# Pooling moved behind the key copies, merged latent-key copies, and an earlier output tail

## The edit

Three edits. In phase A the pooling goes behind the key and latent-query copies; its matmuls now wait for it there. The latent-key matmuls go ahead of the latent-value ones and write into four banks of psA, so that two strided copies replace eight. In phase B the tail of a pair's second tile is emitted ahead of the normalisation of tile 2p+2.

```diff
@@ key, latent-query and gate matmuls; copies
-                ve0k = ve.n + 1
+                ve0k = ve.n
...
-            pool_mark = [0]
...
             @block.vector
             def _(v, T=T, slot=slot):
-                for c in range(NCH):
-                    v.tensor_reduce(
-                        stat6[:, 0:8],
-                        V(o_XF + c * TILE, TILE).rearrange("p (s w) -> p s w", w=POOL),
-                        axis=AX, op=ALU.add)
-                    v.drain()
-                    v.tensor_scalar(V(o_XPOOL + c * NL + T * 8, 8),
-                                    stat6[:, 0:8], 1.0 / POOL, None, ALU.mult)
-                    v.drain()
-                pool_mark[0] = I(ve, v.drain())
                 for oc in range(NCH):
                     v.wait_ge(te.h, te_v[("k", oc)])
...
+                for c in range(NCH):
+                    (the same pooling loop)
+                I(ve, v.drain())
             kg_evac = ve.n
@@ latent keys and values
             def _(t, T=T):
-                t.wait_ge(ve.h, pool_mark[0])
+                t.wait_ge(ve.h, kg_evac)
                 t.wait_ge(sc.h, sc_gate[QC - 1])
+                for oc in range(4):
+                    reg = psA[:, oc * 512:oc * 512 + 8]
+                    (the latent-key matmuls)
                 (the latent-value matmuls)
-                for oc in range(4):
-                    reg = psC[:, 96 + oc * 8:96 + oc * 8 + 8]
-                    (the latent-key matmuls)
...
                 v.wait_ge(te.h, te_v[("gk", 3)])
-                for oc in range(4):
-                    (two tensor_scalar of 64x8, a drain after each)
+                gkd = ar_t.ap()[0:64, o_GKF:o_GKF + 8 * NL].rearrange(
+                    "p (a b n) -> p a b n", b=2, n=NL)
+                gks = psA.ap()[:, 0:2048].rearrange("p (o n) -> p o n", n=512)
+                v.tensor_scalar(gkd[:, :, 0, T * 8:T * 8 + 8],
+                                gks[0:64, :, 0:8], ISQ, None, ALU.mult)
+                v.drain()
+                v.tensor_scalar(gkd[:, :, 1, T * 8:T * 8 + 8],
+                                gks[64:128, :, 0:8], ISQ, None, ALU.mult)
+                I(ve, v.drain())
+                v.wait_ge(te.h, te_v[("gv2",)])
                 v.wait_ge(dgv[par].h, dgv[par].n)
@@ end of a pair in phase B
+            b_tail(Bst)
             if 2 * pair + 2 < nbt_total:
                 emit_ln2(2 * pair + 2)
                 emit_h0(2 * pair + 2)
-            b_tail(Bst)
             if 2 * pair + 3 < nbt_total:
                 emit_x2load(2 * pair + 3)
                 emit_ln2(2 * pair + 3)
                 emit_h0(2 * pair + 3)
```

More of the change, by code:

```diff
@@ L518, in _ @@
                     I(ve, v.drain())
+                for c in range(NCH):
+                    v.tensor_reduce(
+                        stat6[:, 0:8],
+                        V(o_XF + c * TILE, TILE).rearrange("p (s w) -> p s w", w=POOL),
+                        axis=AX, op=ALU.add)
+                    v.drain()
+                    v.tensor_scalar(V(o_XPOOL + c * NL + T * 8, 8),
+                                    stat6[:, 0:8], 1.0 / POOL, None, ALU.mult)
+                    v.drain()
+                I(ve, v.drain())
             kg_evac = ve.n
@@ L553, in _ @@
             def _(t, T=T):
-                t.wait_ge(ve.h, pool_mark[0])
+                t.wait_ge(ve.h, kg_evac)
                 t.wait_ge(sc.h, sc_gate[QC - 1])
+                for oc in range(4):
+                    reg = psA[:, oc * 512:oc * 512 + 8]
+                    for c in range(NCH):
+                        mm = t.matmul(reg, wv_(o_wgk + c * 512 + oc * 128, 128),
+                                      V(o_XPOOL + c * NL + T * 8, 8),
+                                      start=(c == 0), stop=(c == NCH - 1))
+                    te_v[("gk", oc)] = I(te, mm)
                 for og in range(2):
```

## The program it belongs to

```python
x = x + attn(layernorm(x), ...)      # phase A of the kernel
x = x + ffn(layernorm(x), ...)       # phase B of the kernel

# attn: local window attention plus 64 "latent" keys and values per sequence
Q, K, V = x @ wq, x @ wk, x @ wv
GQ = x @ wgq
GK = pool_to_latents(x @ wgk)        # mean over 32 positions
GV = pool_to_latents(x @ wgv)
lp  = softmax(mask(GQ @ GK.T / 8))
rem = (lp @ GV) @ r_out_w
out = sigmoid(gate_l) * local + sigmoid(gate_r) * rem
return out @ w_out

# ffn: three blocks, h starts as x
for blk in range(3):
    y = gelu(layernorm(qlora_linear(h, i0)))
    h = qlora_linear(y, i1) + h
```

## Where the time went without the edit

| | before |
|---|---|
| time, median of 3 runs | 4035.64 us (4029.91 to 4058.01) |
| profiled execution, its own time | 4068.22 us |
| span of its slowest core | 4066.6 us (8 cores: 4016.8 to 4066.6) |
| TensorE matmuls busy | 2479.1 us (61%) |
| DVE busy | 1860.6 us (46%) |
| ScalarE (ACT) busy | 1122.3 us (28%) |
| granted TensorE clock | 0.741 to 0.759 of full speed |

### Profiler output for the unedited kernel

One profiled execution on the slowest core, in us unless ns is written; L12 is line 12 of the kernel. 1 busy time (PEld: TensorE's weight loads), 2 busy tenths in 40 slices (PEclk: granted clock), 3 DMA queues, 4 the chain that ended last, 5 costly groups with the idle time before them and its releaser, 6 DMA issues.

```text
span 4066.6 us, 55688 instructions; the slowest of 8 cores (4016.8 to 4066.6 us)
## 1 busy us (share of the span) xinstructions
PE 2479.1 (61%) x19201; PEld 1576.3 (39%) x19216; DVE 1860.6 (46%) x3815; ACT 1122.3 (28%) x1873; POOL 88.4 (2%) x142
## 2 busy tenths in 40 slices
PE   0566666656666666556337758576674847758575
PEld 0344444334444443344104435343442524435343
DVE  0455554445455544444234445444453544435444
ACT  0122233332222233332463313132232322313232
POOL 1000000000000000000110000000000000000000
PEclk9777776667776767667558878777786868878788
DMA  9011111111212111113230010201101010010101
GB/s 140 14 29 33 33 24 29 35 30 30 34 30 31 33 26 29 35 30 37 65 108 3 16 37 1 52 1 26 27 6 47 1 48 5 17 37 1 47 1 32
DMA packets 259700, 128.08 MB, mean 31 GB/s; under 512 B 229232, under 2 KB 233504, under 8 KB 259424
## 3 DMA queue, kind: packets, MB, share of 16 engines
q1 hardware_dynamic: 224512, 62.94, 8.7%
q0 software_dynamic: 34912, 61.57, 7.2%
HBM read 61.99 MB, written 25.17 MB: 21 GB/s over the span
## 4 chain that ended last, share of the span: by engine, by line
PE 43%; DVE 24%; ACT 10%; issue 10%; DMA 6%; another core or an unknown queue 2%; DVEq 2%; SPq 1%; ACTq 1%; POOLq 0%; POOL 0%
PE psA L1292 8%; PE psA L1476 5%; PE psB L1476 5%; DMA arena<-arena 3%; DVE arena L1419 2%; DVE arena L1413 2%; PE psA L778 2%; PE psA L386 2%; PE psB L909 2%; DVE arena L1399 2%; PE psA L1298 2%; ACT arena L1433 2%; PE psC L1448 2%; ACT L1380 2%
## 5 line engine op out<-in xcount | busy, mean ns | idle before, releaser
L1292 PE MATMUL psA<-arena,wbig 128*128 128x256 bf16 x3072 | 494.2, 315 | 52.8 <-DVEq L1321 52.8
L1292 PEld LDWEIGHTS psA<-arena,wbig 128*128 128x128 bf16 x3072 | 307.0, 110 | 180.9 <-issue 92.5
L778 PE MATMUL psA<-arena 64*128 64x128 bf16 (+1 forms) x960 | 202.7, 342 | 192.4 <-ACT arena L807 122.5
L1318 DVE TENSOR_SCALAR arena<-psA,biasS 128x256 bf16<-128x256 f32 x384 | 185.8, 484 | 256.7 <-PE psA L1298 208.0
L824 DVE TENSOR_TENSOR arena<-arena,mlocS 128x256 bf16<-128x256 bf16 x480 | 140.4, 292 | 219.2 <-ACT arena L807 104.2
L549 ACT ACT_TABLE_LOAD x16 | 20.5, 1283 | 755.7 <-PE psC L477 755.7
L1476 PE MATMUL psA<-arena,wbig 128*128 128x256 bf16 x1536 | 227.4, 298 | 0.0
L386 PE MATMUL psA<-wbig,arena 128*128 128x512 bf16 x497 | 137.0, 439 | 134.7 <-DMA arena<-arena 122.8
L1476 PE MATMUL psB<-arena,wbig 128*128 128x256 bf16 x1536 | 208.7, 281 | 0.0
L461 PE MATMUL psA<-arena,wbig 128*128 128x256 bf16 x1024 | 146.6, 311 | 81.0 <-DVEq L509 55.9
L1433 ACT ACTIVATE arena<-arena,lnbS,lngS 128x256 bf16<-128x256 bf16 x384 | 193.9, 587 | 0.6
(11 more groups left out here) (171 smaller groups left out, 4295.5 us busy)
## 6 DMA issues: line engine op xcount, KB each, us to landing
y<-arena POOLq DMA_DIRECT2D x16, 1024.0 KB, 4.6
arena<-qT POOLq DMA_DIRECT2D x48, 256.0 KB, 2.6
arena<-x_in POOLq DMA_DIRECT2D x16, 512.0 KB, 7.6
x2scr<-arena SPq DMA_DIRECT2D x16, 512.0 KB, 3.7
arena<-x2scr POOLq DMA_DIRECT2D x16, 512.0 KB, 8.4
arena<-arena SPq DMA_TRANSPOSE x224, 3.2
wbig<-wq POOLq DMA_DIRECT2D x1, 2048.0 KB, 18.1
wbig<-wk POOLq DMA_DIRECT2D x1, 2048.0 KB, 29.8
```

Of the source, the lines that this page charges most:

```text
L778: mm = t.matmul(reg[:, hh * 256 + q0c:hh * 256 + q0c + qn], ar_t.ap()[0:64, o_KR + h * 2 * W + sl * W + koff: o_KR + h * 2 * W + sl * W + ...
L1292: t.matmul(reg, wTv(i0, c, oc * 128, 128), V(hin_o + c * TILE, TILE), start=(c == 0), stop=False)
L1318: v.tensor_scalar(V(y1o + oc * TILE, TILE), Y1REGS[oc % 4], biasS[:, i0 * 8 + oc:i0 * 8 + oc + 1], None, ALU.add)
```

## Forecast, written ahead of the run

Where the change acts in phase B, TensorE idles and a chain of DVE work and DMA sets the time. 4035.6 us less 68 (phase B boundaries) and 26 (phase A latent-key copies) gives 3942 us, range 3910 to 3985.

## On the chip

The edit saved 1.7% of the run time.

| | before | after |
|---|---|---|
| median of 10 runs | 4030.86 us (4025.19 to 4058.01) | 3958.57 us (3953.1 to 3986.7) |
| profiled execution, span of its slowest core | 4066.6 us | 3965.6 us |
| spans of the 8 cores | 4016.8 to 4066.6 us | 3941.8 to 3965.6 us |
| TensorE matmuls busy | 2479.1 us (61%) | 2433.5 us (61%) |
| DVE busy | 1860.6 us (46%) | 1845.4 us (47%) |

The ratio is 0.9831, 95% interval 0.9806 to 0.9857: 1.7% faster, 68 us of 4031.

A forecast was written before the change was run, and what follows sets the result against it.

The forecast's parts named there:

- The 9.7 us: Phase B pair boundary: with the tail first, all work before the old tile's transposes leaves the path, 9.7 us each.
- The 8.6 us from which the forecast reasoned: Phase B boundary: the x2 load takes 8.6 us, and the first normalisation just fits while it is under way.
- the phase B term of 68 us: Phase B: gain of 9.7 us at each of seven pair boundaries from moving the tail first, 68 us.
- these cancel: Phase A: DVE's added wait of about 1.2 us for the first key block equals the gates' delay, now covered by pooling.
- 26 us in all: Phase A: merged latent-key copies leave the path, 2.1 us a tile, 34 us for 16 tiles, cut to 26.
- DVE's work is the same sum: Phase A: the pooling moves, but DVE's total work up to the latent products stays unchanged.
- The rival in the forecast: Phase A: 96 key and latent-query products at 1.2 GHz expose the pooling; 70 us lost, 4038 us; no separate chance given.

## Review

### Why the prediction was right, and which step of it failed

**The main cause: a load that nobody covered.** The forecast said that at the end of a pair of tiles in phase B the path runs through a chain in which the x2 load for tile 2p+3 stands alone, and that moving the second tile's tail ahead of the normalisation of tile 2p+2 lets that normalisation run during the load, for 9.7 us at each of 7 boundaries, 68 us. That was right. DVE's waits for x2 loads fell from 56.1 to 11.0 us (core 7 of either trace); the mean boundary, from the last copy of a pair to TensorE's first product that needed DVE again, fell from 31.9 to 22.8 us; phase B became 73 us shorter. With the tail moved alone the kernel took 3959.4 us (ratio 0.981), as with all three edits. And with only the load issued earlier, the tail left where it was, the boundary fell to 24.1 us and the kernel took 3974.0 us (ratio 0.986): it is the load, not the tail's own place, that makes most of it (7.9 of the 9.1 us at a boundary).

**The 9.7 us nearly held, but the path changed its end.** The forecast took 9.7 us off each boundary and let the first normalisation run while the load is under way. In the old order DVE's copy of the LoRA result, which TensorE waited for, ended 31.8 us after the last copy of the old pair; after the change it ends at 22.2 us, 9.6 us earlier (9.2 us on the cores 4 to 7). The normalisation did not quite cover the load: it ended 14.0 us after the last copy, and DVE then waited 1.4 us (means of 56 boundaries). But the load is no longer on the branch that ends last. In all 56 boundaries TensorE came to the product that needs DVE's copy without a pause, 0.6 us after that copy had ended: it was held by the first normalisation, its transposes, and its own LoRA and large products behind them, which the moved tail delays from 11.6 to 19.3 us. So the boundaries gave 9.1 us each, 64 us in all (8.9 and 62 us on the cores 4 to 7). The load itself did not become faster: over the 56 boundaries it landed a median of 6.4 us after its issue began, in both orders. The 8.6 us from which the forecast reasoned came from core 2, where most loads took longer.

**Not in the sum: TensorE's clock inside the pairs.** The pairs themselves became 10.8 us shorter (1660.7 to 1649.9 us, median of cores). In the old order TensorE ran the eight small LoRA products and the first eight large products of the next tile from 11.6 us after the last copy on, and then idled for 16.7 us until 31.9 us. With the tail moved these sixteen come at 19.3 us, right ahead of the other large products. From its first product that needs DVE to its last, a pair's first layer then took 9.2 us instead of 10.7, at a mean granted clock of 0.93 instead of 0.78 (with the tail alone moved 9.0 us and 0.95). With the load alone moved it stayed at 10.7 us and 0.78: there the sixteen still ran at 11.6 us, and 8.8 us of idleness followed. The layer after it took 8.6 us in all of them. One boundary of the kernel before, in the windows view (the third number from the end is the granted clock; the stretches are the boundary; the first layer of one tile; the first layer of the other):

```profile
2585.30:2619.50 34.20, 3.68 (x16) 2.05 (x16) 12.76 (x28) 3.38 (x6) 2.14 (x3) 0.51 0.38 92
2619.50:2630.20 10.70, 10.67 (x68) 6.62 (x69) 3.09 (x7) 0.00 (x0) 0.00 (x0) 0.81 0.47 51
2630.20:2640.90 10.70, 10.61 (x83) 7.02 (x81) 4.34 (x10) 3.29 (x3) 0.00 (x0) 1.00 0.01 2
```

TensorE's granted clock was 0.51 in the boundary, 0.81 in the first layer behind it and 1.00 in the next. After the change, the stretch from the LoRA products to the end of the first layer had 0.88:

```profile
2561.90:2581.00 19.10, 0.00 (x0) 0.00 (x1) 10.58 (x21) 3.11 (x5) 2.14 (x3) 0.54 0.62 165
2581.00:2592.80 11.80, 11.76 (x80) 7.63 (x80) 5.14 (x14) 0.27 (x2) 0.00 (x0) 0.88 0.37 46
```

Part of the slow stretch is now spent on those sixteen products while DVE still normalises. The Trainium skill says on its page "TensorE: Matmul & The Clock Gate", section "What's actually happening", that a gate sets the array's clock by how busy it has been recently and that an idle array gets 1.2 GHz; the 0.51 in the boundary agrees.

That the phase B term of 68 us came out near the measured 73 is therefore in part luck: 62 to 64 us are the boundaries, the rest is this gain, which the forecast did not have.

**The step that failed: "these cancel", the price of the moved pooling.** The forecast said that pooling moved behind the key and latent-query copies costs nothing, since DVE's added wait for the first key block and the gates that no longer hold back the latent products cancel, and that the merged latent-key copies take 2.1 us off each of 16 tiles, cut to 1.6 us, 26 us in all. Both phase A edits alone gave a ratio of 1.0002 (0.9971 to 1.0033). With the moved tail in both kernels, the latent-key edit alone took 18 us off (3941.3 against 3959.4 us), and moving the pooling as well put 17 us back on (3958.6 us). The means over 8 cores and 15 tiles show where it went, in us from the end of the previous tile's output copies:

| | before | after | pooling put back |
|---|---|---|---|
| TensorE's key and latent-query products | 18.7 | 14.0 | 18.6 |
| start of the latent products | 21.3 | 21.7 | 21.2 |
| from there to the last latent copy | 6.7 | 5.5 | 5.2 |
| from the last latent copy to the first latent score | 2.9 | 3.6 | 3.4 |
| first latent score | 30.9 | 30.8 | 29.7 |

The copies gave what they should: from the start of the last latent product to the end of the last latent copy it went from 3.3 to 1.4 us. But three things took it back. The latent products ran longer, 4.1 instead of 3.4 us from the first to the start of the last, at a granted clock of 0.52 instead of 0.76: the first latent-value matmuls took 311 ns on average, 252 before (slowest cores). They started 0.4 us later: DVE waited 1.4 us ahead of its first key copy instead of 0.2, so its copies and pooling ended 1.3 us later, while the gates, which before let the latent products start 1.3 us after DVE's last copy, no longer hold them back: they start 0.4 us after the pooling, so only 0.9 us came back. And the small DMA of the latent values took a median of 2.3 us instead of 1.6 (one core of each trace). It is issued 4.2 us after the x load of the next tile on the same queue, where it had been 6.4 us; that it meets the load's traffic is likely but not shown. Sum: -1.9 + 0.8 + 0.4 + 0.7 = 0.0 us.

**The pooling move is a loss by itself.** With the pooling put back ahead of the copies and the other two edits kept, the kernel took 3941.3 us against 3958.6 us after the change (their ratios to the kernel before are 0.9755 and 0.9831). TensorE's key stage became 4.7 us shorter by the move, but it only reached its end sooner and then waited for DVE. By the last two columns of the table the move costs 1.1 us a tile: 0.5 us by the later start, 0.4 us in the latent products, and 0.2 us in the small DMA behind them. The forecast saw that DVE's work is the same sum; it took the two waits to be equal, and it left out what TensorE's idling does to the products behind it: from the last latent-query product to the first latent one, with only the small gate products between, it was 7.5 us with the move and 2.3 us without, and the granted clock of the latent products 0.52 and 0.66. The rival in the forecast, all 96 products at 1.2 GHz, did not come: they took 14.0 us, 146 ns each.

**Open.** Why the latent products run at 0.66 of the clock with the latent-key products first and at 0.76 in the kernel before, with the same 2.3 us ahead of them, wasn't tried. Whether the longer DMA of the latent values is due to the x load alone wasn't tried either; the correlation of the two distances is all there is. In the kernel with the pooling put back, the quarter of tiles with the shortest distance (3.8 us) waited 2.8 us from issue to the first score, the quarter with the longest (5.4 us) 1.6 us.

### What to carry to other kernels

When a stage boundary leaves the main engine idle, look for the load that nothing covers: issue it first, or put work of the other tile between its issue and its use; here that was worth 1.4 to 1.9% although no instruction was saved. On an engine that is the bottleneck of a stage, reordering its own work saves nothing by itself: here it let TensorE finish sooner and then idle, and it cost 17 us, because DVE's first work now had to wait for TensorE (1.2 us a tile more) and TensorE ran its next products at a lower granted clock (0.52 instead of 0.66).

### What the runs showed of the hardware

- Where work stands in an idle stretch can decide the clock behind it: sixteen products at 11.6 us, with 16.7 us (or 8.8 us) of idleness behind them, left the next layer at 10.7 us and a granted clock of 0.78; at 19.3 us, right ahead of it, at 9.2 us and 0.93 (means of 7 boundaries on 8 cores).
- The x2 load of 512 KB landed in a median of 6.4 us at the boundaries, in the old order behind the tail's store and in the new one. On core 2 of the kernel before most took about 8.3 us; why is not shown.
- A DMA of 8 KB took 1.6 us in the typical tile and up to 2.9 us (core 4 before), and a median of 2.3 us where it was issued nearer to the x load. The Trainium skill's page "DMA: Bandwidth & Descriptors", section "Issuing engines are not separate DMA queues", says that DMAs run on the same 16 DMA engines and interleave with each other, whichever engine started them; the 2.3 us agree with that, though no run isolates it.
